# A step's eight logits and its unit first, its value products last, in a cross-attention of 6,272 keys

## The chip, the cores and the metric

The kernel runs on one core of a Trainium2 chip. The metric is the device time in microseconds (us) of one execution; lower is better. The core's engines work side by side, each through its own instructions in order, and wait for each other by semaphores: TensorE (PE, matrix products), VectorE (DVE), ScalarE (ACT), GpSimd (POOL) and SyncE (SP, which here issues DMAs). TensorE writes into PSUM, eight banks, which VectorE and ScalarE read.

## What is computed

One layer over 64 latent rows: cross-attention to 6,272 context rows, self-attention, and a mixture of experts. The change lies wholly in the cross-attention, whose core is, for 16 heads of 8 numbers, each split into two halves of 4:

```
q = layernorm(x) @ qw.T + qb;  k = ctx @ kw.T + kb;  v = ctx @ vw.T + vb
logits_1 = einsum('bhtd,bhsd->bhts', q1, k1) * SCALING
logits_2 = einsum('bhtd,bhsd->bhts', q2, k2) * SCALING
a1 = softmax(logits_1);  a2 = softmax(logits_2)      # over the 6,272 keys
out = einsum('bhts,bhsd->bhtd', a1 - lam * a2, v) * (1 - LAMBDA_INIT)
x = x + out @ out_proj_weight.T + out_proj_bias
```

The self-attention and the experts that follow (here "the tail") need the finished result.

## The kernel before

The 16 heads are worked off in eight **groups** of two heads. Within a group the two heads lie on the two halves of TensorE's 128 rows (`tile(s)`, 64 rows each), so a logit matmul uses one half of the array and one of each half can run together. The 6,272 keys are 49 tiles of 128, taken four at a time: a group has 13 **steps** p = 0 to 12 (`PAIRS`), of which the last holds a single tile.

A group goes over its keys twice.

- **Pass one, units of maxima.** `pass1` multiplies 448 keys with the queries, two matmuls, one for each half (L1042). VectorE reduces each result to a maximum (L930) and so frees one of the two PSUM buffers; unit n waits for the reduction of unit n - 2 (`p1_empty`). A group has 14 units. After the last one VectorE forms the negated maximum of the group.
- **The row of maxima.** `max_row` lays queries and negated maximum together in one entry of the ring (L1056, L1058); ScalarE copies it out as `qmax`, the queries of the second pass. All logits of a group need this copy.
- **Pass two, logits.** `logits` makes one 128 x 128 block (L1071). A step has eight: four blocks for each head, and each head's four fill one **entry** of the `ring`, three PSUM banks used in rotation (`RING = 3`). Before the first logit of an entry, `entry_free` waits until ScalarE has read the entry three places back. ScalarE reads an entry with one exponential of 128 x 512 into `probs` (L871) and counts up `ring_read`.
- **Value products.** `values` multiplies a step's exponentials with the values, four tiles in f32 (L1087), eight small matmuls for the last step of a group (L1094), and adds them up in one PSUM bank (`acc`). It waits until ScalarE has read the step's second entry. The first values of a group also wait until ScalarE has saved the sums of the group before (`save_sums`, L877).

The order of all this on TensorE is written out by hand in the loop over g and p in the tensor block. Before, a step in the middle of a group is issued as: two logits of the first entry, the values of an earlier step, the six other logits, a unit. The units run ahead of their group: each group issues the next group's, and the first few of the one after that. At the last step the row of maxima of the next group comes first, then the two logits of the single tile, the values, two units. ScalarE's order is fixed too: two exponentials a step, the copy of `qmax` ahead of the last step's pair, and the save of the sums after the second step's pair.

The keys of a group lie stacked in one of three SBUF buffers (`kst`). Those of group 2 come through DRAM (`kparts_dram`), those of later groups are fetched by SP when a buffer's last logits are out (L698). The last group has no units; the matmuls that fold the saved sums (`sums`, L387) stand there instead, one group a step.

Of the kernel before, what the change touches and what calls it, by code (L numbers as in the profile page):

```python
# [15 lines left out]
T = 64  # L16
S = 6272
D = 128
H = 16
HD = D // H  # L20
SUB = HD // 2
GROUPS = H // 2
# [7 lines left out]
U = 2 * CHUNKS  # L30
# [20 lines left out]
PAIRS = 13  # L51
# [2 lines left out]
RING = 3  # L54
PROBS = 8
KBUF = 3
AHEAD = 4
LAG = 2
FIRST_VALUES = 4
SPLIT1 = 4 * CK  # L60
PER_SLOT = 2 * PAIRS + 1
LAST_E = PER_SLOT * GROUPS - 1
# [35 lines left out]
def perceiver_layer(nc, a_in, ctx_in, b_in, w1_in, w2_in, d_in, bias_scratch, kparts_dram, out):  # L98
    with ExitStack() as ctx:
# [103 lines left out]
        def d_(k, n):  # L203
            return wd[0:n, D_AT[k][0]:D_AT[k][1]]
# [9 lines left out]
        b_in_s = sem("b_loaded")  # L214
        d_in_s = sem("d_loaded")
# [42 lines left out]
        p1_empty = sem("pass1_reduced")  # L258
        m_ready = sem("negmax_ready")
        ring_full = sem("ring_entry_full")  # L260
        ring_read = sem("ring_entry_read")
# [56 lines left out]
        rel_ps = sem("rel_in_psum")  # L318
# [6 lines left out]
        def entry(g, p, s):  # L325

            return PER_SLOT * g + 1 + 2 * p + s + (p == PAIRS - 1 and g < GROUPS - 1)

        def row_entry(g):

            return PER_SLOT * g - 2 if g else 0
# [9 lines left out]
        def bank(i):  # L341
            return p1[:, i // 2, i % 2, :] if i < 4 else ring[:, i - 4, :] if i < 7 else acc[:, :]
# [484 lines left out]
        def _(act):  # L827
# [53 lines left out]
            for g in range(GROUPS):  # L881
                for p in range(PAIRS):
                    if p == PAIRS - 1 and g < GROUPS - 1:
                        max_row(g + 1)
                    exponents(g, p)
                    if g == 0 and p < len(LATE_V):
                        t0, nt = LATE_V[p]
                        act.wait_ge(unit_full, len(UNITS) + p + 1)
                        save_values(t0, nt, bank(7)[:, 0:nt * D])
                    if g > 0 and p == 1:  # L890
                        save_sums(g - 1)
                    if g == GROUPS - 1 and p == 5:
                        act.wait_ge(lam_s, 2)
                        nc.scalar.activation(lame[:, :], lamd[:, :], ACT.Exp).then_inc(lam_e, 1)
# [101 lines left out]
        def _(pe):  # L996
# [49 lines left out]
            def max_row(g):  # L1046

                e = row_entry(g)
                if g == 0:
                    bank_read(pe, 4 + e % RING)  # L1050
                    pe.wait_ge(id16_done, 1)
                    pe.wait_ge(idm_done, 1)
                else:
                    pe.wait_ge(ring_read, e - RING + 1)
                dst = ring[:, e % RING, 0:COLS]
                pe.matmul(dst, ident16[:, :], qraw[:, g, :], start=True, stop=False, skip_group_check=True)  # L1056
                pe.wait_ge(m_ready, g + 1)
                pe.matmul(dst, negmax[:, g % 2, :], ident_m[:, :], start=False, stop=True,  # L1058
                          skip_group_check=True).then_inc(ring_full, 1)

            def entry_free(e):

                if e >= RING:
                    pe.wait_ge(ring_read, e - RING + 1)
                else:
                    bank_read(pe, 4 + e % RING)

            def logits(g, p, s, i):

                t = NT * p + i  # L1070
                return pe.matmul(ring[:, entry(g, p, s) % RING, COLS * i:COLS * i + COLS],  # L1071
                                 kst[tile(s), g % KBUF, P * t:P * t + P], qmax[tile(s), g % 2, :],
                                 start=True, stop=True)
# [58 lines left out]
            max_row(0)  # L1132

            issued = 1 + max(u for k, u in ORDER if k == "m")
            waiting, used = [], 0
            for g in range(GROUPS):
                for p in range(PAIRS):
                    if g == 0:
                        ready = 0 if p < FIRST_VALUES else min(2, p - LAG + 1 - used)
                        target = issued + 1 + (p % 4 == 3)  # L1140
                    else:
                        ready = (1, 1, 0, 2)[p] if p < 4 else 1
                        target = U * (g + 1) + AHEAD + (p + 1) * U // PAIRS
                    if p == 0:
                        pe.wait_ge(ring_read, row_entry(g) + 1)
                    if p == PAIRS - 1:
                        if g < GROUPS - 1:
                            max_row(g + 1)
                        for s in range(2):
                            entry_free(entry(g, p, s))  # L1150
                            logits(g, p, s, 0).then_inc(ring_full, 1)
                    else:
                        entry_free(entry(g, p, 0))
                        for i in range(2):
                            logits(g, p, 0, i)
                    if p not in (0, PAIRS - 1):
                        for _ in range(ready):
                            values(*waiting.pop(0))
                            used += 1
                    if p < PAIRS - 1:  # L1160
                        entry_free(entry(g, p, 1))
                        for s, i in ((1, 0), (0, 2), (1, 1), (0, 3)):
                            last = logits(g, p, s, i)
                        last.then_inc(ring_full, 1)
                        for i in (2, 3):
                            last = logits(g, p, 1, i)
                        last.then_inc(ring_full, 1)
                    if p in (0, PAIRS - 1):
                        for _ in range(ready):
                            values(*waiting.pop(0))  # L1170
                            used += 1
                    waiting.append((g, p))
                    if g == 0 and p < len(LATE_V):
                        t0, nt = LATE_V[p]
                        if p > 0:
                            pe.wait_ge(v_read, V_BLOCKS + p)
                        else:
                            bank_read(pe, 7)
                        project_values(t0, nt, bank(7))
                    while issued < min(target, U * GROUPS):  # L1180
                        pass1(issued)
                        issued += 1
                    if g == GROUPS - 1:
                        if p == 4:
                            pe.wait_ge(p1_empty, U * GROUPS)
                            pe.wait_ge(d_in_s, 16)
                            pe.matmul(bank(1)[0:H, 0:2 * T - 1], d_("table", 32), d_("onehot", 32),
                                      start=True, stop=True).then_inc(rel_ps, 1)
                            pe.wait_ge(b_in_s, 16)
                        if 5 <= p < 5 + GROUPS - 1:  # L1190
                            sums(pe, p - 5)
            while waiting:
                values(*waiting.pop(0))
            tail_pe(pe)
# [82 lines left out]
```

## Time and profile before

| what | us |
|---|---|
| runs: median (lowest to highest) of 3 | 209.85 (206.47 to 213.48) |
| the profiled execution, its own time | 206.92 |
| its span, first to last instruction | 205.1 |
| TensorE busy | 188.6 (92%) |
| VectorE busy | 146.9 (72%) |
| ScalarE busy | 134.5 (66%) |
| granted TensorE clock, mean | 0.999 of full speed |

The projections of keys, queries and values take the first 37 us, the eight groups run from there to 174.7 us, and the tail fills the last 30 us. A busy TensorE isn't necessarily a TensorE at its peak: matmuls are pipelined, so distances from start to start tell more than durations.

### The profile page before, as it was taken

The page shows a single profiled execution, that of the slowest core. Times are in us where ns is not written, and L with a number is a line of the kernel's source. Part 1 is how long each engine was busy: PE and PEld are TensorE (multiplying, and loading weights), DVE is VectorE, ACT ScalarE, POOL GpSimd, SP SyncE. Part 2 cuts the span into 40 slices and gives each one's busy share as a digit, 9 for nine tenths or more (in the row PEclk, how much of TensorE's full clock was granted, in tenths as well). Part 3 has the DMA queues.
Part 4 walks back from the last instruction along what each step waited for, and adds up shares of the span by engine and source line. Part 5 has one row for each costly group of instructions (what it writes and reads, how often), then busy time and mean ns, then how long its engine had stood idle before and what let it go on. Part 6 is the DMA issues. An engine that isn't in the chain of part 4 may idle for free.

```text
span 205.1 us, 5762 instructions
## 1 busy us (share of the span) xinstructions
PE 188.6 (92%) x2468; PEld 99.4 (48%) x2468; DVE 146.9 (72%) x202; ACT 134.5 (66%) x272; POOL 86.0 (42%) x80
## 2 busy tenths in 40 slices
PE   7999999889889989999989999998997999887993
PEld 2254668644344434444434444444443466554882
DVE  5459788699898989989979979998980010355373
ACT  2265544767778968968977986996898867122330
POOL 6465568002099999878999990000000000101000
PEclk9999999999999999999999999999999999999999
DMA  6953139993993162253353004000000020000000
GB/s 198 415 152 55 28 51 100 222 415 105 378 274 114 17 245 54 80 151 138 102 136 127 3 3 157 3 0 3 0 3 5 2 54 0 0 3 2 3 3 6
DMA packets 6073, 19.53 MB, mean 95 GB/s; under 512 B 1952, under 2 KB 2720, under 8 KB 5664
## 3 DMA queue, kind: packets, MB, share of 16 engines
q1 hardware_dynamic: 4528, 13.79, 22.7%
q0 software_dynamic: 1232, 4.46, 7.3%
q10 hardware_dynamic: 288, 0.92, 1.5%
q8 instruction: 19, 0.31, 0.7%
q14 instruction: 6, 0.05, 0.1%
HBM read 14.31 MB, written 3.25 MB: 86 GB/s over the span
## 4 chain that ended last, share of the span: by engine, by line
PE 65%; DMA 10%; ACT 7%; issue 7%; DVE 5%; SPq 4%; POOL 1%; POOLq 0%; ACTq 0%; DVEq 0%
PE acc L1087 21%; PE ring L1071 16%; PE p L1042 9%; ACT probs L871 6%; DMA key_parts<-kparts 6%; PE ring L1002 5%; SPq L698 3%; DVE mx L930 3%; DMA wa<-a_in 2%; PE p L387 2%; DMA kst<-key_parts 2%; PE p L409 2%; PE ring L409 1%; PE p L1002 1%; PE acc L409 1%
## 5 line engine op out<-in xcount | busy, mean ns | idle before, releaser
L930 DVE TENSOR_REDUCE mx<-p 128x2 f32<-128x896 f32 x112 | 119.0, 1089 | 13.8 <-PE p L1042 10.8
L871 ACT ACTIVATE probs<-ring 128x512 f32<-128x512 f32 (+1 forms) x208 | 108.4, 574 | 25.6 <-PE ring L1071 22.3
L1071 PE MATMUL ring<-qmax,kst 64*128 64x128 f16 x784 | 62.3, 219 | 4.7 <-ACT probs L871 4.1
L1087 PE MATMUL acc<-probs,vall 128*18 128x256 f32 x768 | 58.3, 385 | 0.4
L1071 PEld LDWEIGHTS ring<-qmax,kst 64*128 64x128 f16 x784 | 34.1, 94 | 49.1 <-ACT probs L871 41.7
L1042 PE MATMUL p<-kst,qraw 64*128 64x448 f16 x224 | 45.3, 353 | 2.8 <-DVE mx L930 1.9
L569 POOL TENSOR_TENSOR rstd<-veps,power 64x1 f32<-64x1 f32 x3 | 1.7, 557 | 67.6 <-DVE veps L577 65.3
L797 POOL TENSOR_SCALAR ctxT<-ctxT 128x1024 f32<-128x1024 f32 (+1 forms) x9 | 23.6, 2623 | 7.1 <-DMA ctxT<-w_in 6.6
L1042 PEld LDWEIGHTS p<-kst,qraw 64*128 64x128 f16 x224 | 15.9, 93 | 15.3 <-issue 5.6
L1087 PEld LDWEIGHTS acc<-probs,vall 128*18 128x18 f32 x768 | 14.3, 96 | 11.1 <-issue 1.5
L789 POOL DMA_DIRECT2D ctxT<-w_in x9 | 5.6, 619 | 16.7 <-DMA key_parts<-kparts 14.6
L1002 PE MATMUL ring<-ctxT,wk 128*128 128x448 f32 x24 | 11.6, 578 | 0.0
L801 POOL TENSOR_TENSOR kparts<-ctxT,kparts 128x1024 f16<-128x1024 f32 (+1 forms) x5 | 9.7, 1939 | 0.4
L844 ACT ACTIVATE kparts<-ring,bk 128x448 f16<-128x448 f32 x6 | 3.8, 633 | 7.9 <-PE ring L1002 7.8
L801 POOL TENSOR_TENSOR ctxT<-ctxT 128x1024 f16<-128x1024 f32 x4 | 8.5, 2135 | 0.3
L586 DVE RECIPROCAL rec<-p 128x16 f32<-128x16 f32 x1 | 0.3, 258 | 11.0 <-PE p L387 11.0
L942 DVE SCALAR_TENSOR_TENSOR kparts<-ring,bk,kparts 128x448 f16<-128x448 f32 x6 | 4.1, 682 | 5.0 <-ACT kparts L844 5.0
L763 POOL CAST kparts<-accs 128x448 f16<-128x448 f32 x7 | 3.9, 563 | 8.6 <-ACT accs L849 8.6
L1011 PE MATMUL acc<-wa,ctxT 128*128 128x128 f32 x50 | 7.2, 285 | 0.3 <-ACT vall L836 0.3
L765 POOL TENSOR_TENSOR kparts<-accs,kparts 128x448 f16<-128x448 f32 x7 | 7.2, 1035 | 0.6
L1011 PEld LDWEIGHTS acc<-wa,ctxT 128*128 128x128 f32 x50 | 6.3, 191 | 1.9 <-issue 1.1
L1011 PE MATMUL ring<-wa,ctxT 128*128 128x128 f32 x48 | 6.8, 286 | 0.0
(198 smaller groups left out, 168.7 us busy)
## 6 DMA issues: line engine op xcount, KB each, us to landing
kst<-key_parts SPq DMA_DIRECT2D x12, 392.0 KB, 4.3
ctxT<-w_in POOLq DMA_DIRECT2D x8, 512.0 KB, 4.5
ctxT<-ctx_in SPq DMA_DIRECT2D x5, 448.0 KB, 7.4
key_parts<-kparts SPq DMA_DIRECT2D x1, 1792.0 KB, 11.1
key_parts<-kparts SPq DMA_DIRECT2D x1, 1344.0 KB, 12.6
ctxT<-ctx_in ACTq DMA_DIRECT2D x2, 448.0 KB, 5.0
kst<-kparts SPq DMA_DIRECT2D x14, 56.0 KB, 2.2
wb<-b_in SPq DMA_DIRECT2D x1, 614.5 KB, 10.2
```

Of the source, the lines that this page charges most:

```text
L409: last = pe.matmul(out, w(wn), x(xn_), start=False, stop=True, skip_group_check=True)
L698: sp.dma_start(dst, src).then_inc(done, 16)
L765: nc.gpsimd.tensor_tensor(kparts[:, 1, k], kf[:, n % 2, :], kparts[:, 0, k], ALU.subtract).then_inc(klo_odd, 1)
L797: nc.gpsimd.tensor_scalar(w, w, WSCALE, None, ALU.mult).then_inc(w_scaled, 1)
L801: nc.gpsimd.tensor_tensor(part[:, 1, k0:k1], w, part[:, 0, k0:k1], ALU.subtract).then_inc(w_split, 1)
L871: nc.scalar.activation(probs[:, q % PROBS, s, 0:n, :], ring[:, e % RING, 0:n * COLS].rearrange("p (i n) -> p i n", n=COLS), ACT.Exp, scale ...
L930: nc.vector.tensor_reduce(mx[:, g % 2, :, u], p1[:, n % 2, :, 0:UK], AX.X, ALU.max).then_inc(p1_empty, 1)
L1002: pe.matmul(bank(UNIT_BANK[i])[:, 0:UK], wk16[:, :], ctxT[:, UK * u:UK * u + UK], start=True, stop=True).then_inc(unit_full, 1)
L1011: last = pe.matmul(dst[:, P * t:P * t + P], ctxT[:, k:k + P], a_("wv"), start=True, stop=True)
L1042: last = pe.matmul(p1[:, n % 2, s, 0:UK], qraw[tile(s), g, :], kst[tile(s), g % KBUF, UK * u:UK * u + UK], start=True, stop=True)
L1071: return pe.matmul(ring[:, entry(g, p, s) % RING, COLS * i:COLS * i + COLS], kst[tile(s), g % KBUF, P * t:P * t + P], qmax[tile(s), g % 2, :],
L1087: last = pe.matmul(sums_ps[row:row + 2 * VW, :, :], vall[:, t, g, :], probs[:, q % PROBS, :, i, :], start=(t < 4), stop=(t >= KT - 5), ski ...
```

## The change

Three things are moved; no matmul, exponential, reduction or DMA is added or taken away.

1. In a step, the eight logits are issued together, then the unit, then the values. Only in step 2 of a group (`CAUGHT_UP`) a step's values still stand between two and six logits.
2. At a group's end, one unit and one step's values stand between the next group's row of maxima and the two logits of the single tile; one unit follows these, and then come the next group's first logits. The values left over (two steps, one of them the small one) come after step 0's unit. How many units and values each step issues is now a table for the first, the middle and the last groups (`UNITS_AT`, `VALUES_AT`).
3. ScalarE saves a group's sums after the first step's exponentials of the next group, no longer after the second's. In the last group the sums of the groups before are folded one step earlier.

```diff
-AHEAD = 4
-LAG = 2
-FIRST_VALUES = 4
+CAUGHT_UP = 2
+FIRST_SUMS = 4
+UNITS_AT = ((1, 1, 1, 1, 1, 1, 2, 1, 1, 2, 1, 1), (1,) * 12, (0,) * 12)
...
-                    if g > 0 and p == 1:
+                    if g > 0 and p == 0:
                         save_sums(g - 1)
...
+                kind = 0 if g == 0 else 2 if g == GROUPS - 1 else 1
+                pe.wait_ge(ring_read, row_entry(g) + 1)
+                for p in range(PAIRS - 1):
+                    entry_free(entry(g, p, 0))
+                    for i in range(2):
+                        logits(g, p, 0, i)
+                    if g > 0 and p == CAUGHT_UP:
+                        next_values(1)
+                    entry_free(entry(g, p, 1))
+                    for s, i in ((1, 0), (0, 2), (1, 1), (0, 3)):
+                        last = logits(g, p, s, i)
+                    last.then_inc(ring_full, 1)
+                    for i in (2, 3):
+                        last = logits(g, p, 1, i)
+                    last.then_inc(ring_full, 1)
                     waiting.append((g, p))
+                    units(UNITS_AT[kind][p])
+                    if g == GROUPS - 1 and p == FIRST_SUMS - 1:
...
+                    elif g == GROUPS - 1 and FIRST_SUMS <= p < FIRST_SUMS + GROUPS - 1:
+                        sums(pe, p - FIRST_SUMS)
+                    next_values(VALUES_AT[kind][p])
...
+                if g < GROUPS - 1:
+                    max_row(g + 1)
+                    units(1)
+                next_values(1)
+                for s in range(2):
+                    entry_free(entry(g, PAIRS - 1, s))
+                    logits(g, PAIRS - 1, s, 0).then_inc(ring_full, 1)
+                waiting.append((g, PAIRS - 1))
+                if g == 0:
+                    next_values(1)
+                units(1)
```

In the rows of order below, a matmul's output and inputs stand with their size, and behind them the semaphores that it waits for: `ring_entry_read` is ScalarE's count of entries read, `pass1_reduced` VectorE's of units, `negmax_ready` the group's maximum, `sums_saved` the save. Line numbers after are two higher (L1073 logits, L1044 units, L1089 values).

TensorE, a step in the middle of group 4, before:

```order
L1071 MATMUL ring<-qmax,kst 128x128 [waits ring_entry_read]
L1071 MATMUL ring<-qmax,kst 128x128
L1087 MATMUL acc<-probs,vall 18x256 [waits ring_entry_read]
L1087 MATMUL acc<-probs,vall 18x256 x3
L1071 MATMUL ring<-qmax,kst 128x128 [waits ring_entry_read]
L1071 MATMUL ring<-qmax,kst 128x128 x5
L1042 MATMUL p<-kst,qraw 128x448 [waits pass1_reduced]
L1042 MATMUL p<-kst,qraw 128x448
```

TensorE, the same place after:

```order
L1073 MATMUL ring<-qmax,kst 128x128 [waits ring_entry_read]
L1073 MATMUL ring<-qmax,kst 128x128
L1073 MATMUL ring<-qmax,kst 128x128 [waits ring_entry_read]
L1073 MATMUL ring<-qmax,kst 128x128 x5
L1044 MATMUL p<-kst,qraw 128x448 [waits pass1_reduced]
L1044 MATMUL p<-kst,qraw 128x448
L1089 MATMUL acc<-probs,vall 18x256 [waits ring_entry_read]
L1089 MATMUL acc<-probs,vall 18x256 x3
```

The first two logits moved from ahead of the values to behind those of the step before, next to the six others; the values now follow a unit. Before, step p held the values of step p - 2; now it holds those of step p - 1, and between one step's unit and the next step's six logits the same values stand as before.

TensorE, the end of group 3 and the beginning of group 4, before:

```order
L1056 MATMUL ring<-qraw,ident 128x128 [waits ring_entry_read]
L1058 MATMUL ring<-ident_m,negmax 128x128 [waits negmax_ready]
L1071 MATMUL ring<-qmax,kst 128x128 [waits ring_entry_read] x2
L1087 MATMUL acc<-probs,vall 18x256 [waits ring_entry_read]
L1087 MATMUL acc<-probs,vall 18x256 x3
L1042 MATMUL p<-kst,qraw 128x448 [waits pass1_reduced]
L1042 MATMUL p<-kst,qraw 128x448
L1042 MATMUL p<-kst,qraw 128x448 [waits pass1_reduced]
L1042 MATMUL p<-kst,qraw 128x448
L1071 MATMUL ring<-qmax,kst 128x128 [waits ring_entry_read]
L1071 MATMUL ring<-qmax,kst 128x128
```

TensorE, the same place after:

```order
L1058 MATMUL ring<-qraw,ident 128x128 [waits ring_entry_read]
L1060 MATMUL ring<-ident_m,negmax 128x128 [waits negmax_ready]
L1044 MATMUL p<-kst,qraw 128x448 [waits pass1_reduced]
L1044 MATMUL p<-kst,qraw 128x448
L1089 MATMUL acc<-probs,vall 18x256 [waits ring_entry_read]
L1089 MATMUL acc<-probs,vall 18x256 x3
L1073 MATMUL ring<-qmax,kst 128x128 [waits ring_entry_read] x2
L1044 MATMUL p<-kst,qraw 128x448 [waits pass1_reduced]
L1044 MATMUL p<-kst,qraw 128x448
L1073 MATMUL ring<-qmax,kst 128x128 [waits ring_entry_read]
L1073 MATMUL ring<-qmax,kst 128x128
```

A unit and a step's values moved between the row and the single tile's two logits; one unit is left between these and the next group's first logits.

TensorE, a step of the last group, before:

```order
L1071 MATMUL ring<-qmax,kst 128x128 [waits ring_entry_read]
L1071 MATMUL ring<-qmax,kst 128x128
L1087 MATMUL acc<-probs,vall 18x256 [waits ring_entry_read]
L1087 MATMUL acc<-probs,vall 18x256 x3
L1071 MATMUL ring<-qmax,kst 128x128 [waits ring_entry_read]
L1071 MATMUL ring<-qmax,kst 128x128 x5
L387 MATMUL p<-wb,accs 128x9 [waits sums_saved]
L387 MATMUL p<-wb,accs 128x9
```

TensorE, the same place after:

```order
L1073 MATMUL ring<-qmax,kst 128x128 [waits ring_entry_read]
L1073 MATMUL ring<-qmax,kst 128x128
L1073 MATMUL ring<-qmax,kst 128x128 [waits ring_entry_read]
L1073 MATMUL ring<-qmax,kst 128x128 x5
L389 MATMUL p<-wb,accs 128x9 [waits sums_saved]
L389 MATMUL p<-wb,accs 128x9
L1089 MATMUL acc<-probs,vall 18x256 [waits ring_entry_read]
L1089 MATMUL acc<-probs,vall 18x256 x3
```

Here the values moved behind the folding matmuls, and the eight logits stand together.

## Rows read from the trace of the kernel before

**Rows 1.** The page's first part: busy us, share of the span, instructions.

```profile
PE 188.6 (92%) x2468; PEld 99.4 (48%) x2468; DVE 146.9 (72%) x202; ACT 134.5 (66%) x272; POOL 86.0 (42%) x80
```

**Rows 2.** ScalarE's timeline: start, us, line, xcount [idle before, releaser].

```profile
73.77 1.08 ACT L871 ACTIVATE probs<-ring 128x512 f32<-128x512 f32 x2 [1.04 <-PE ring L1071]
...
78.36 10.28 ACT L871 ACTIVATE probs<-ring 128x512 f32<-128x512 f32 x18 [0.53 <-PE ring L1071]
...
90.29 1.08 ACT L871 ACTIVATE probs<-ring 128x512 f32<-128x512 f32 x2 [1.05 <-PE ring L1071]
```

**Rows 3.** TensorE's timeline, two steps in the middle of a group.

```profile
101.39 0.34 PE L1071 MATMUL ring<-qmax,kst 64*128 64x128 f16 x5
101.51 0.35 PE L1042 MATMUL p<-kst,qraw 64*128 64x448 f16 x1
...
101.62 0.35 PE L1042 MATMUL p<-kst,qraw 64*128 64x448 f16 x1
101.70 0.27 PE L1071 MATMUL ring<-qmax,kst 64*128 64x128 f16 x2
101.90 0.63 PE L1087 MATMUL acc<-probs,vall 128*18 128x256 f32 x8
102.46 0.34 PE L1071 MATMUL ring<-qmax,kst 64*128 64x128 f16 x5
...
102.70 0.35 PE L1042 MATMUL p<-kst,qraw 64*128 64x448 f16 x1
102.91 0.28 PE L1071 MATMUL ring<-qmax,kst 64*128 64x128 f16 x2
103.13 0.63 PE L1087 MATMUL acc<-probs,vall 128*18 128x256 f32 x8
```

**Rows 4.** VectorE's timeline, one group from its start.

```profile
89.82 5.08 DVE L930 TENSOR_REDUCE mx<-p 128x2 f32<-128x896 f32 x5 [0.94 <-PE p L1042]
95.11 7.99 DVE L930 TENSOR_REDUCE mx<-p 128x2 f32<-128x896 f32 x7 [0.20 <-PE p L1042]
```

**Rows 5.** TensorE's timeline in the first group: eight logits, then a unit.

```profile
42.01 0.39 PE L1071 MATMUL ring<-qmax,kst 64*128 64x128 f16 x8
42.24 0.35 PE L1042 MATMUL p<-kst,qraw 64*128 64x448 f16 x2
```

**Rows 6.** TensorE's timeline at a group's end: row of maxima, small last values.

```profile
71.24 0.44 PE L1058 MATMUL ring<-ident_m,negmax 128*128 128x128 f32 x2
71.70 0.23 PE L1071 MATMUL ring<-qmax,kst 64*128 64x128 f16 x1
...
74.86 0.31 PE L1094 MATMUL acc<-probs,vall 128*18 128x64 f32 x8
```

**Rows 7.** The page's DMA issues: size, median us from issue to landing.

```profile
kst<-key_parts SPq DMA_DIRECT2D x12, 392.0 KB, 4.3
```

**Rows 8.** TensorE's timeline: wait for keys, first logits of groups 1 and 7, last values.

```profile
53.66 0.36 PE L1042 MATMUL p<-kst,qraw 64*128 64x448 f16 x2 [0.89 <-DMA kst<-key_parts]
...
57.07 0.39 PE L1071 MATMUL ring<-qmax,kst 64*128 64x128 f16 x8
...
155.75 0.40 PE L1071 MATMUL ring<-qmax,kst 64*128 64x128 f16 x8
...
174.34 0.29 PE L1094 MATMUL acc<-probs,vall 128*18 128x64 f32 x8
```

**Rows 9.** TensorE's timeline, a step of the last group.

```profile
163.29 0.28 PE L1071 MATMUL ring<-qmax,kst 64*128 64x128 f16 x2
163.50 0.63 PE L1087 MATMUL acc<-probs,vall 128*18 128x256 f32 x8
164.06 0.40 PE L1071 MATMUL ring<-qmax,kst 64*128 64x128 f16 x6
164.39 0.61 PE L387 MATMUL p<-wb,accs 128*128 128x9 f32 x4
164.93 0.28 PE L1071 MATMUL ring<-qmax,kst 64*128 64x128 f16 x2
```

More of the change, by code:

```diff
@@ L56 @@
 KBUF = 3
-AHEAD = 4
-LAG = 2
-FIRST_VALUES = 4
+CAUGHT_UP = 2
+FIRST_SUMS = 4
+UNITS_AT = ((1, 1, 1, 1, 1, 1, 2, 1, 1, 2, 1, 1), (1,) * 12, (0,) * 12)
+VALUES_AT = ((0, 0, 0, 0, 2, 2, 1, 1, 1, 1, 1, 0), (2, 0, 1, 1, 1, 1, 1, 1, 1, 1, 1, 0), (2, 0, 1, 1, 1, 1, 1, 1, 1, 1, 1, 0))
 SPLIT1 = 4 * CK
@@ L1134, in _ @@
             issued = 1 + max(u for k, u in ORDER if k == "m")
-            waiting, used = [], 0
-            for g in range(GROUPS):
[L1137 to L1171, printed above, removed]
-                    waiting.append((g, p))
@@ new lines, in _, with units, next_values @@
+            waiting, summed = [], 0
+            def units(n):
+                nonlocal issued
+                for _ in range(min(n, U * GROUPS - issued)):
+                    pass1(issued)
+                    issued += 1
+            def next_values(n):
+                for _ in range(n):
+                    values(*waiting.pop(0))
+            for g in range(GROUPS):
+                kind = 0 if g == 0 else 2 if g == GROUPS - 1 else 1
[13 more added lines that the diff above has]
+                    last.then_inc(ring_full, 1)
+                    waiting.append((g, p))
+                    units(UNITS_AT[kind][p])
+                    if g == GROUPS - 1 and p == FIRST_SUMS - 1:
+                        pe.wait_ge(p1_empty, U * GROUPS)
+                        pe.wait_ge(d_in_s, 16)
+                        pe.matmul(bank(1)[0:H, 0:2 * T - 1], d_("table", 32), d_("onehot", 32),
+                                  start=True, stop=True).then_inc(rel_ps, 1)
+                        pe.wait_ge(b_in_s, 16)
+                    elif g == GROUPS - 1 and FIRST_SUMS <= p < FIRST_SUMS + GROUPS - 1:
+                        sums(pe, p - FIRST_SUMS)
+                    next_values(VALUES_AT[kind][p])
@@ L1179, in _ @@
                         project_values(t0, nt, bank(7))
[L1180 to L1191, printed above, removed]
+                if g < GROUPS - 1:
[9 more added lines that the diff above has]
+                units(1)
             while waiting:
```

## The prediction

> **What bounds the kernel now.** I read the page's first part, then the timeline of each engine in the eight groups, and last the stretches where TensorE stands still. Below, L8 is a step's eight logit matmuls, L2 its first two and L6 the other six, P one unit of maxima (two matmuls), V one step's value products.
>
> TensorE is the busiest engine, 92% of the span [rows 1]. ScalarE shows what a group costs: its first pair of exponents starts at 73.77 us in one group and at 90.29 in the next, a period of 16.52 us [rows 2]. Nine steps of that period are one run of 18 exponents in 10.28 us, 1.14 us a step. The two that start the pattern stand alone, with 1.04 us of idle time ahead of the first [rows 2]. So there are two things to look for: why a step in the run takes 1.14 us, and what is lost around a group's end.
>
> The run: TensorE's steps alternate [rows 3]. From L6 at 101.39 the next L6 comes at 102.46, 1.07 us later. Then values at 101.90 and 103.13 lie 1.23 us apart: the second unit starts at 102.70 and L2 only at 102.91, where in the fast step 101.62 is followed by 101.70. The extra time is a wait for an exponent to free an entry of the three-entry ring. Two steps take 2.30 us, 1.15 each. This is a loop: L6 fills the ring, ScalarE reads two entries, only then may L2 start, V stands behind L2 and the next L6 behind V. VectorE isn't the limit: where nothing holds it back five reductions take 5.08 us; with one of 1.09, the start-to-start time is (5.08 - 1.09)/4 = 1.00 us, 14.0 us for a group's 14. In the run its seven take 7.99 us, 1.14 each, because TensorE supplies them so [rows 4].
>
> **The steady step.** No matmul is added or removed. L2 moves from ahead of V to behind it, beside its own L6, and P stands ahead of V where it stood ahead of L2. The new step is L8, P, V. Its three intervals:
> - L8 to P: 0.23 us, from 42.01 to 42.24, the one place before where eight logits go straight into a unit [rows 5]. L6 to P was 0.12 (101.39 to 101.51) [rows 3].
> - P to V never occurs before. From the first matmul of P to V is 0.39 us with L2 between (101.51 to 101.90); P to the next logits is 0.19 (101.51 to 101.70) [rows 3]. So P to V lies between 0.19 and 0.39. I take 0.33: with eight logits the two halves of the array end closer together, so that the unit's second matmul need not start 0.11 us after its first as at 101.51 and 101.62.
> - V to logits: 0.56 us, 101.90 to 102.46 [rows 3].
>
> The sum is 0.23 + 0.33 + 0.56 = 1.12 us; with 0.39 it is 1.18. The lower end is 1.07, the fast step of before, which issues the same matmuls without a wait. (0.19 would give 0.98, but the fast step says that this is out of reach.)
>
> One rule speaks for the upper end. TensorE: Matmul & The Clock Gate, section Part 3 (The mechanism), in the Trainium skill, says that a weight load overlaps running matmuls only when it targets other row groups; V's weights span all 128 rows, so they would wait for both halves of P. By that rule the step is 1.18 and the total some 4 us above my sum. The row agrees in part: the 0.39 already holds such a switch.
>
> Who waits: what L2 waited for (the exponents of the step before) V now waits for; it is the count that V names before too, where L2 ahead of it had waited already. Behind a waiting V on TensorE stand all the next step's logits. The loop after is 2.30 us, less the 0.22 between L2 and V (102.91 to 103.13), which no longer lies between ScalarE's release and V, plus 0.23 - 0.12 = 0.11 because the ring fills later when eight logits go first: 2.19 us for two steps, 1.10 each. That is just under 1.12, so TensorE, not the loop, should set the step, with nearly no margin.
>
> **The group's end.** The order changes from unit, row of maxima, last logits, V, two units, L8 to row, unit, V, last logits, unit, L8. One period, from L8 of step 0:
> - steps 0 and 3 to 10: 9 x 1.12 = 10.08;
> - the small last values, at most 0.31 [rows 6], taken as 0.25;
> - step 1, with no values behind it: 0.23 + 0.19 = 0.42;
> - step 2, with a V inside: 0.22 + 0.56 + 0.12 + 0.33 + 0.56 = 1.79;
> - step 11 and the end: 0.23 + 0.33 to the row, about 0.5 for the row (0.46 from its second matmul, 71.24 to 71.70 [rows 6]), 0.33 + 0.56 for unit and V, 0.2 for the last two logits, 0.19 to the next L8: 2.34.
>
> That is 14.9 us. Three units now fall within little more than 2 us there, and VectorE takes 1.00 us each; so the unit of the next step 0 must wait some 0.3 us. I carry 15.2 us, a gain of 1.32 us a group. It stays above VectorE's 14.0. ScalarE's save of the sums moves one step forward; it stands behind the last values, as V of step 0 now does, and two other steps' logits cover it, so I count nothing. If that cover is gone, V of step 0 waits a few tenths once a group.
>
> The keys of a later group are fetched once the last logits are out. V ahead of them delays that by 0.56 us. The transfer lands in 4.3 us [rows 7] and its first unit comes some eleven steps (12 us) later: hidden, with more than half to spare. SP issues it as before; POOL's queue is not touched.
>
> **The first group.** Nothing ahead of 53.66 us counts: there a unit waits for keys from DRAM [rows 8], and those leave with the projections, which don't change. TensorE arrives there sooner and waits longer. After the stall the new order has one V more left to do (0.56 us), since step 10's values follow its unit. Adding my intervals from 53.66 gives 57.4 for group 1's first logits, against 57.07 [rows 8]: a loss of about 0.3.
>
> **The last group.** It has no units. A step there takes 1.64 us, from 163.29 to 164.93: L2 0.21, V 0.56, L6 0.33, the summing matmuls 0.54 [rows 9], with TensorE never waiting. Putting L2 beside L6 removes the 0.21 and adds at most 0.11; I take 0.05, so 0.16 a step, 1.1 us for seven, with 0.2 for the ends: 1.3.
>
> **The sum.** Group 1 starts at 57.4; six periods of 15.2 are 91.2, less 0.7 (no backlog on VectorE in group 1, no units at group 6's end): the last group's L8 comes at 147.9 where it was 155.75 [rows 8]. That is 7.85 us; with 1.3 of the last group 9.1 in all. What follows 174.34 [rows 8] is the same work, shifted. The profiled execution took 206.92 us (span 205.1), so 197.8. The runs shown are 206.47, 209.85 and 213.48: the profiled one is near the fastest and 2.9 below their median. I give 197.8 on its basis and let the upper end of the range take that scatter. With steps of 1.07 it is 3.3 us less, 194.5; with 1.18, 4 us more, 201.8.
>
> **Rivals.**
> 1. *The wait only changes its name.* V waits for the exponents as L2 did and the step stays at 1.15 to 1.18. For it: the loop's margin is 0.02 us. Against it: 0.22 us do leave the loop. Only the group's end and the last group gain fully: 199.5 to 202, still faster. Chance 0.15.
> 2. *VectorE becomes the bound.* If the 1.14 us a reduction of the long run [rows 4] is its own rate and not TensorE's supply, 14 cost 16.0 us, the gain is 0.4 a group, and a unit that waits now stops V and the next L8 too. Total 206.92 - 6 x 0.4 - 1.3 + 0.3 = 203.5, within 2%. Against it: five at 1.00. Chance 0.10.
> 3. *Slower: the switch from unit to values.* P uses the two row halves apart, V the whole array with f32 weights, and some 73 steps now make that switch with no logits between. If it costs 0.33 + 9.1/73 = 0.46 us from the unit's start, all is given back; at 0.51 it is over 2% slower. At 0.6, say, the total is 0.27 x 73 - 9.1 = 10.6 above, 217. Against it: the longest such stretch seen is 0.39, with two logits in it. Chance 0.05.
> 4. *More than forecast.* The step is 1.07 or less and the end's waits vanish: 6 x 0.3 below 194.5, 192.5 to 194. Chance 0.10.
> 5. *It does not do what it says*: L8 still breaks in two if the second entry isn't free. That is rival 1's case, with its price.
>
> **The numbers.** My forecast has 0.60. The likeliest time is 197.8 us. The range 193.5 to 203 spans the bounds of the step and rival 1; outside lie most of rivals 2 and 3 and part of 4, under 0.2. What a measurement of this kernel can tell from no change is about 2%, 4.1 us. Faster by more: forecast, rivals 1 and 4, 0.85. Within 2%: rival 2, 0.10. Slower: rival 3, 0.05.
>
> **What would show it.** ScalarE's period between groups near 15.2 us; L8 to L8 in the run at 1.12 with every step alike, no longer alternating; TensorE's waits for exponents nearly gone in the run; P to V near 0.33; one short wait for a reduction per group, at step 0; group 1 starting near 57.4; last-group steps near 1.48. I am wrong if a unit waits in the run (rival 2), if V starts more than 0.45 us after its unit with no exponent ending then (rival 3), or if the stall at 53.66 moves.

## The result, and the profile after

| | before | after |
|---|---|---|
| median of four executions, us | 208.43 (206.47 to 213.48) | 195.32 (194.56 to 200.1) |
| profiled execution, us (span) | 206.92 (205.1) | 195.04 (193.2) |
| ratio after / before, 95% interval | | 0.943 (0.939 to 0.948) |
| a group's period, us | 16.52 | 14.89 |

Some executions of either kernel take several us longer at a lower granted clock (the changed one's 200.1 us at 0.982); the ratios, here and below, are of the others. The time fell by 5.7%, into the range; the profiled 195.04 us is 2.8 below the 197.8 that was forecast from the profiled execution before. TensorE is still the busiest engine, with the same matmuls in 11.9 us less. Its busy time of [rows 1] shrinks too, since short waits count as busy where they fall within the modelled duration of the matmul ahead: in [rows 3] the unit's half from 102.70 is counted to 103.05, though the next logits start only at 102.91.

```profile
PE 181.3 (94%) x2468; PEld 92.5 (48%) x2468; DVE 145.7 (75%) x202; ACT 135.2 (70%) x272; POOL 86.0 (44%) x80
```

ScalarE's timeline around a group's end answers to [rows 2] (start, duration, instruction, count, in brackets the idle time before it and its releaser):

```profile
86.81 1.08 ACT L873 ACTIVATE probs<-ring 128x512 f32<-128x512 f32 x2 [0.27 <-PE ring L1073]
87.83 0.37 ACT L879 COPY accs<-acc 128x256 f32<-128x256 f32 x1
88.19 11.10 ACT L873 ACTIVATE probs<-ring 128x512 f32<-128x512 f32 x20
...
101.70 1.08 ACT L873 ACTIVATE probs<-ring 128x512 f32<-128x512 f32 x2 [0.28 <-PE ring L1073]
102.72 0.37 ACT L879 COPY accs<-acc 128x256 f32<-128x256 f32 x1
```

From 86.81 to 101.70 is the period, 14.89 us. The idle times of 1.04 us ahead of a group's first pair of exponents and 0.53 ahead of its long run are gone: there is one pair after 0.27 us, the save, then 20 exponents without a gap, 11.10/10 = 1.11 us a step. Below, a period's length is read from one save to the next (87.83 to 102.72 here).

TensorE, two steps in the middle of a group, answers to [rows 3]:

```profile
107.09 0.40 PE L1073 MATMUL ring<-qmax,kst 64*128 64x128 f16 x8
107.32 0.36 PE L1044 MATMUL p<-kst,qraw 64*128 64x448 f16 x2
107.61 0.63 PE L1089 MATMUL acc<-probs,vall 128*18 128x256 f32 x8
108.17 0.40 PE L1073 MATMUL ring<-qmax,kst 64*128 64x128 f16 x7
108.40 0.35 PE L1044 MATMUL p<-kst,qraw 64*128 64x448 f16 x1
108.41 0.22 PE L1073 MATMUL ring<-qmax,kst 64*128 64x128 f16 x1
108.46 0.35 PE L1044 MATMUL p<-kst,qraw 64*128 64x448 f16 x1
108.74 0.63 PE L1089 MATMUL acc<-probs,vall 128*18 128x256 f32 x8
109.30 0.40 PE L1073 MATMUL ring<-qmax,kst 64*128 64x128 f16 x8
```

L8 to P 0.23, P to V 0.29 and 0.34, V to L8 0.56. The steps take 1.08 and 1.13 us in turn, 1.11 on average (1.15 before). In the longer one the unit's second matmul starts 0.06 us after its first. ScalarE's timeline, in two windows that show single exponentials, says why:

```profile
107.58 0.60 ACT L873 ACTIVATE probs<-ring 128x512 f32<-128x512 f32 x1
...
108.66 0.60 ACT L873 ACTIVATE probs<-ring 128x512 f32<-128x512 f32 x1
```

A step's second entry of the ring is free once ScalarE has read the first entry of the step before. The exponential from 107.58 is done at 108.18, just behind the first logit at 108.17; so the second head's logits start late, and with them the unit's second half and V. The exponential from 108.66 is done at 109.26, ahead of the logits at 109.30, and nothing is held up. TensorE's order alone costs 0.23 + 0.29 + 0.56 = 1.08 us, and the ring adds 0.06 to every second step.

TensorE from step 11 of one group to step 1 of the next; [rows 6] had its row of maxima:

```profile
113.73 0.40 PE L1073 MATMUL ring<-qmax,kst 64*128 64x128 f16 x8
113.97 0.36 PE L1044 MATMUL p<-kst,qraw 64*128 64x448 f16 x2
114.26 0.23 PE L1058 MATMUL ring<-qraw,ident 128*128 128x128 f16 x1
114.32 0.44 PE L1060 MATMUL ring<-ident_m,negmax 128*128 128x128 f32 x2
114.70 0.36 PE L1044 MATMUL p<-kst,qraw 64*128 64x448 f16 x2
114.99 0.63 PE L1089 MATMUL acc<-probs,vall 128*18 128x256 f32 x8
115.55 0.23 PE L1073 MATMUL ring<-qmax,kst 64*128 64x128 f16 x2
115.62 0.35 PE L1044 MATMUL p<-kst,qraw 64*128 64x448 f16 x2
115.81 0.80 PE L1073 MATMUL ring<-qmax,kst 64*128 64x128 f16 x8
116.51 0.36 PE L1044 MATMUL p<-kst,qraw 64*128 64x448 f16 x2
116.81 0.63 PE L1089 MATMUL acc<-probs,vall 128*18 128x256 f32 x8
117.25 0.29 PE L1096 MATMUL acc<-probs,vall 128*18 128x64 f32 x8
117.48 0.40 PE L1073 MATMUL ring<-qmax,kst 64*128 64x128 f16 x8
```

One long wait is left: step 0's unit comes 0.70 us after its logits (115.81 to 116.51) instead of 0.23. The rows of the weight loads (PEld) and of VectorE at that place say for whom:

```profile
116.20 0.22 PEld L1073 LDWEIGHTS ring<-qmax,kst 64*128 64x128 f16 x6 [0.30 <-ACT probs L873]
```

```profile
98.48 14.76 DVE L932 TENSOR_REDUCE mx<-p 128x2 f32<-128x896 f32 x14
...
115.37 1.08 DVE L932 TENSOR_REDUCE mx<-p 128x2 f32<-128x896 f32 x1
```

Six of the eight logits wait for the exponential of the single tile, which frees their entry. The reduction that the unit at 116.51 needs (the last row) ends at 115.37 + 1.08 = 116.45, later still, and the unit starts 0.06 us behind it: first the exponential holds the logits, then the reduction holds the unit. And VectorE, which had gaps of 0.94 and 0.20 us in [rows 4], has one row for all 14 reductions of a group, 14.76 of 14.89 us: it looks like a bound, which experiment 4 tests.

The anchors of [rows 8] and the step of the last group of [rows 9], TensorE's timeline:

```profile
53.00 0.36 PE L1044 MATMUL p<-kst,qraw 64*128 64x448 f16 x2 [0.99 <-DMA kst<-key_parts]
...
56.59 0.39 PE L1073 MATMUL ring<-qmax,kst 64*128 64x128 f16 x8
...
145.37 0.69 PE L1073 MATMUL ring<-qmax,kst 64*128 64x128 f16 x8
...
150.35 0.40 PE L1073 MATMUL ring<-qmax,kst 64*128 64x128 f16 x8
150.68 0.61 PE L389 MATMUL p<-wb,accs 128*128 128x9 f32 x4
151.22 0.63 PE L1089 MATMUL acc<-probs,vall 128*18 128x256 f32 x8
151.78 0.40 PE L1073 MATMUL ring<-qmax,kst 64*128 64x128 f16 x8
...
162.45 0.30 PE L1096 MATMUL acc<-probs,vall 128*18 128x64 f32 x8
```

They divide the 11.88 us between the two profiled executions. The stall ends 0.66 earlier (53.66 to 53.00). From there to group 1 it is 3.59 after 3.41: 0.18 lost. From group 1's first logits to the last group's, 88.78 after 98.68: 9.90 gained. The last group to its small values, 17.08 after 18.59: 1.51 gained. After that both run 30.8 us to the span's end. The sum is 0.66 - 0.18 + 9.90 + 1.51 = 11.89.

### The profile page after: what moved, and what is told of

Its sections match the earlier page's. It is cut to its first block, busy times and chain, and to the rows that moved or that the text cites. A ratio compares the mean times of both kernels' runs of the same rounds, so it can differ in the third digit from the quotient of the medians.

```text
span 193.2 us, 5762 instructions
## 1 busy us (share of the span) xinstructions
PE 181.3 (94%) x2468; PEld 92.5 (48%) x2468; DVE 145.7 (75%) x202; ACT 135.2 (70%) x272; POOL 86.0 (44%) x80
## 4 chain that ended last, share of the span: by engine, by line
PE 71%; DMA 11%; issue 6%; SPq 4%; ACT 3%; DVE 2%; POOL 1%; POOLq 0%; DVEq 0%; ACTq 0%
PE acc L1089 25%; PE ring L1073 16%; PE p L1044 10%; DMA key_parts<-kparts 7%; PE ring L1004 6%; SPq L700 3%; ACT probs L873 2%; PE p L389 2%; DMA wa<-a_in 2%; PE p L411 2%; DMA kst<-key_parts 2%; PE ring L411 1%; PE ring L1060 1%; PE p L1004 1%; PE acc L411 1%
## 5 line engine op out<-in xcount | busy, mean ns | idle before, releaser
L932 DVE TENSOR_REDUCE mx<-p 128x2 f32<-128x896 f32 x112 | 117.8, 1088 | 5.4 <-PE p L1044 4.0
L1089 PE MATMUL acc<-probs,vall 128*18 128x256 f32 x768 | 59.8, 385 | 0.5 <-ACT probs L873 0.3
L1073 PE MATMUL ring<-qmax,kst 64*128 64x128 f16 x784 | 46.2, 219 | 1.5 <-ACT probs L873 0.4
L1073 PEld LDWEIGHTS ring<-qmax,kst 64*128 64x128 f16 x784 | 26.8, 94 | 41.7 <-ACT probs L873 27.5
L1044 PE MATMUL p<-kst,qraw 64*128 64x448 f16 x224 | 41.9, 352 | 1.5 <-DMA kst<-key_parts 1.0
L1089 PEld LDWEIGHTS acc<-probs,vall 128*18 128x18 f32 x768 | 13.3, 96 | 19.6 <-ACT probs L873 14.9
L1044 PEld LDWEIGHTS p<-kst,qraw 64*128 64x128 f16 x224 | 13.2, 94 | 8.3 <-issue 3.0
```

The lines of the kernel that those rows point to most:

```text
L932: nc.vector.tensor_reduce(mx[:, g % 2, :, u], p1[:, n % 2, :, 0:UK], AX.X, ALU.max).then_inc(p1_empty, 1)
L1044: last = pe.matmul(p1[:, n % 2, s, 0:UK], qraw[tile(s), g, :], kst[tile(s), g % KBUF, UK * u:UK * u + UK], start=True, stop=True)
L1089: last = pe.matmul(sums_ps[row:row + 2 * VW, :, :], vall[:, t, g, :], probs[:, q % PROBS, :, i, :], start=(t < 4), stop=(t >= KT - 5), ski ...
```

## The experiments

The theory: a step costs what TensorE's own order costs, 1.11 us, and the rest of the gain is the group's end, where the late row, units and save had each stood behind something. The rivals: VectorE sets the new period; the exponents, through the ring, set it; only one of the three moves matters. "Period" and "last group" are the distances between saves. The kernel before had medians of 208.42 us beside experiments 1 to 4 and 207.15 beside 5 to 8.

**1. The step order undone**, end and save kept.

```diff
-VALUES_AT = (... (2, 0, 1, 1, 1, 1, 1, 1, 1, 1, 1, 0), (2, 0, 1, 1, 1, 1, 1, 1, 1, 1, 1, 0))
+VALUES_AT = (... (2, 0, 0, 0, 0, 0, 0, 0, 0, 0, 0, 0), (2, 0, 0, 0, 0, 0, 0, 0, 0, 0, 0, 0))
-                    if g > 0 and p == CAUGHT_UP:
+                    if g > 0 and p >= CAUGHT_UP:
```

> The changed kernel, but in groups 1 to 7 the values stand between two and six logits again (from step 2 on); the group's end and the save stay as changed. Theory (the two logits ahead of the values cost 0.22 us inside the loop of ring, exponents and values): the step in the run goes from 1.11 back to 1.15 us and the last group's from 1.43 to 1.64: 8 x 0.045 x 6 + 7 x 0.21 = 3.7 us more than the changed kernel's 195.0, 198.7. Rival (the order within the step is nearly the whole gain, the group's end changed little): 203 or more.

199.96 us, 0.965 of before (0.957 to 0.973). Two saves of ScalarE's timeline:

```profile
104.30 0.37 ACT L879 COPY accs<-acc 128x256 f32<-128x256 f32 x1
...
119.62 0.37 ACT L879 COPY accs<-acc 128x256 f32<-128x256 f32 x1
```

The period is 15.34 on average (here 15.32), 0.45 above the changed kernel's; the last group takes 17.42 for 15.79. Of the 5.1 us between the profiled executions (200.13 and 195.04), 2.4 lie in the groups, 1.6 in the last group and 0.3 at the start; 0.7 lies in the tail, where the granted clock averaged 0.93 between 165 and 190 us, and isn't the order's. So the step order is worth about 4 us here.

**2. The group's end undone**, steps and save kept.

```diff
                     max_row(g + 1)
+                if g == 0:
                     units(1)
-                next_values(1)
+                    next_values(1)
                 for s in range(2):
...
+                next_values(1)
                 waiting.append((g, PAIRS - 1))
-                if g == 0:
-                    next_values(1)
-                units(1)
+                units(1 if g == 0 else 2)
```

> The changed kernel, but in groups 1 to 7 the end is in the old order: row of maxima, last two logits, values, two units, then the next group's logits. Theory (the two units in a row wait for VectorE ahead of the next group's logits, and ScalarE stands idle): 0.3 to 0.5 us a group at six ends, 197 to 198, and ScalarE's idle time ahead of a group's first exponents back near 1 us. Rival (the end's order is free, since VectorE and ScalarE have slack there): 195.0 within 0.5.

Median 203.46 us (201.43 to 206.32), too scattered for a ratio; the profiled execution took 201.43. TensorE and VectorE at a group's end:

```profile
103.12 0.23 PE L1073 MATMUL ring<-qmax,kst 64*128 64x128 f16 x1 [0.26 <-ACT probs L873]
...
105.39 0.36 PE L1044 MATMUL p<-kst,qraw 64*128 64x448 f16 x2 [0.78 <-DVE mx L932]
```

```profile
104.24 6.12 DVE L932 TENSOR_REDUCE mx<-p 128x2 f32<-128x896 f32 x6 [1.31 <-PE p L1044]
```

The period is 16.01, 1.12 more: over twice what I expected. (The rows are of the one group with a longer period, 16.29; in the others VectorE's idle time is 1.03 us and the unit's wait the same 0.78.) ScalarE's idle time ahead of a group's first exponents is 1.04 us again, as expected. The single tile's two logits wait for ScalarE with nothing between them and the row, so the units behind them come late; VectorE stands idle, then has three units to do, and step 0's unit waits 0.78 for it with values and logits behind it. The unit and the values moved in between do two things: they fill TensorE's wait and feed VectorE.

**3. The save undone**, steps and end kept.

```diff
-                    if g > 0 and p == 0:
+                    if g > 0 and p == 1:
                         save_sums(g - 1)
```

> The changed kernel, but ScalarE saves a group's sums after the second step's exponents again. Theory: step 0's values, which now come at step 2, wait for the save, some 0.9 us later than now, and the next logits stand behind them: 0.9 x 7 = 6 us, 200 to 201.5. Rival (the save was covered by other steps' logits, as the prediction counted it): at most 1 us, 195 to 196.

Median 206.57 us, the profiled execution 204.61; 0.989 (0.983 to 0.995): most of the gain is lost by one line. TensorE, then ScalarE, in step 2:

```profile
92.04 0.63 PE L1089 MATMUL acc<-probs,vall 128*18 128x256 f32 x8 [1.29 <-ACT accs L879]
```

```profile
91.52 0.38 ACT L879 COPY accs<-acc 128x256 f32<-128x256 f32 x1
92.99 1.08 ACT L873 ACTIVATE probs<-ring 128x512 f32<-128x512 f32 x2 [1.09 <-PE ring L1073]
```

The values wait 1.29 us for the save; then ScalarE waits 1.09 for the logits that stand behind those values. The period is 16.22, 1.33 more where I expected 0.9. (Another 0.8 us or so of the total is the tail, at a granted clock of 0.93.)

**4. Is VectorE the bound?** Each reduction reads half.

```diff
-                nc.vector.tensor_reduce(mx[:, g % 2, :, u], p1[:, n % 2, :, 0:UK], ...
+                nc.vector.tensor_reduce(mx[:, g % 2, :, u], p1[:, n % 2, :, 0:UK // 2], ...
```

> The changed kernel with each reduction reading only the first half of its unit's keys (224 of 448 columns for each head; the other half is left out of the maxima): VectorE's work falls by about half. Theory (TensorE sets the period of 14.9 us, VectorE only follows): 194 to 195, at most 0.2 us a group less. Rival (VectorE's chain of 14 reductions, 14.76 us in a period of 14.89, is the bound now): 2 to 5 us less, 190 to 193, with a period of 14.5 or less.

196.64 us, 0.952 (0.948 to 0.956). VectorE's timeline, in the long run of steps:

```profile
98.18 0.63 DVE L932 TENSOR_REDUCE mx<-p 128x2 f32<-128x448 f32 x1 [0.51 <-PE p L1044]
```

A reduction takes 0.63 instead of 1.09 us, VectorE waits about half a microsecond for every unit, and the period is 14.85: 0.04 less. VectorE's unbroken row in the changed kernel is supply by TensorE, as in [rows 4], and it is not the bound. That the total isn't lower has another reason, in TensorE's timeline and in its granted clock (in the second fence, one microsecond's window: the third number from the end):

```profile
53.67 0.36 PE L1044 MATMUL p<-kst,qraw 64*128 64x448 f16 x2 [2.18 <-DMA kst<-key_parts]
...
56.28 1.06 PE L1089 MATMUL acc<-probs,vall 128*18 128x256 f32 x8
```

```profile
56.00:57.00 1.00, 1.00 (x10) 0.16 (x8) 0.60 (x1) 0.26 (x2) 0.17 (x1) 0.50 1.24 410
```

TensorE stands 2.18 us at the wait for keys instead of 0.99: it comes there 0.53 us earlier (the logits ahead of the wait start at 51.09 for 51.62), and the keys are there 0.67 later (53.67 for 53.00). Then the granted clock is 0.51, 0.50 and 0.50 in the three microseconds from 55 and 0.78 in the next, and a V takes 1.06 us instead of 0.63.

**5. Do the exponents set the step?** Each step's values one step later.

```diff
-VALUES_AT = (... (2, 0, 1, 1, 1, 1, 1, 1, 1, 1, 1, 0), (2, 0, 1, 1, 1, 1, 1, 1, 1, 1, 1, 0))
+VALUES_AT = (... (2, 0, 0, 1, 1, 1, 1, 1, 1, 1, 1, 1), (2, 0, 0, 1, 1, 1, 1, 1, 1, 1, 1, 1))
```

> The changed kernel with the values one step later from step 2 on (those of step p - 2 behind step p's unit; one step's values more ahead of the row of maxima), so that their exponents have long been read. Theory A (in the run the values still wait a little for the exponents just before them; 11.5 us of such waits stand against weight loads): the step goes from 1.11 to 1.08 us, 8 x 0.03 x 6 = 1.4 us less, 193.6. Theory B (TensorE's own order of matmuls sets 1.11 and the waits are only nominal): 195.0 within 0.5, or more if the later row of maxima costs.

198.21 us, 0.962 (0.955 to 0.970). In the run, logits start at 107.05, 108.12, 109.26, 110.34 and 111.48: the same alternating steps of 1.08 and 1.14, although each V now reads exponents that are a step older. So V's wait for its exponents doesn't set the step. It doesn't follow that TensorE's order sets the whole 1.11: the wait of the second entry, which this edit leaves alone, is here too (an exponential from 107.54 is done at 108.14, behind the logit at 108.12). That wait is read from the rows; no run took it away. The period is 15.37, 0.48 more. The place that one V left early in the group gains nothing, as six logits now wait 0.39 us for ScalarE there (at 105.97). The loss is at the end: the row of maxima stands behind one more V, and ScalarE waits ahead of the single tile (0.41 in the changed kernel):

```profile
102.16 0.45 ACT L873 ACTIVATE probs<-ring 128x128 f32<-128x128 f32 x2 [0.74 <-PE ring L1073]
```

**6. Values ahead of the unit**, so that the loop through the ring binds.

```diff
+                    first = g > 0 and CAUGHT_UP <= p
+                    if first:
+                        next_values(VALUES_AT[kind][p])
                     units(UNITS_AT[kind][p])
...
-                    next_values(VALUES_AT[kind][p])
+                    if not first:
+                        next_values(VALUES_AT[kind][p])
```

> The changed kernel with the unit behind the values from step 2 of groups 1 to 7 on: eight logits, values, unit. Theory (loop: the values stand right behind the next step's logits, wait for the exponents, and the unit then delays the next logits by 0.2 us): two steps take 1.6 + 0.56 + 0.2 = 2.37 us, 1.19 each in place of 1.11, 8 x 0.08 x 6 = 3.8 more, 199. Rival (the same matmuls, and the switch from unit to values is saved): 195 or less.

Median 202.46 us, the profiled execution 202.14; 0.980 (0.974 to 0.987). Values in TensorE's timeline, and the unit behind the row of maxima:

```profile
103.37 0.36 PE L1044 MATMUL p<-kst,qraw 64*128 64x448 f16 x2 [0.34 <-DVE mx L932]
...
107.95 0.63 PE L1089 MATMUL acc<-probs,vall 128*18 128x256 f32 x8
...
109.06 0.63 PE L1089 MATMUL acc<-probs,vall 128*18 128x256 f32 x8
...
110.33 0.63 PE L1089 MATMUL acc<-probs,vall 128*18 128x256 f32 x8
```

Steps of 1.11 and 1.27 us, 1.19 on average, as the loop theory had said; with the unit ahead, it fills the time in which V would wait. The period is 16.21, 1.32 above the changed kernel's: 0.75 of it in steps 2 to 10, 0.10 in step 0, and 0.47 from step 11 to the end, where the unit behind the row now waits 0.34 us for VectorE (first line). That last part was not in my figure for the total, about 199.

**7. An attempt to gain more**: two units of the first group moved behind the stall of 53 us.

```diff
-UNITS_AT = ((1, 1, 1, 1, 1, 1, 2, 1, 1, 2, 1, 1), (1,) * 12, (0,) * 12)
+UNITS_AT = ((1, 1, 1, 1, 1, 1, 2, 1, 1, 2, 0, 0), (1,) * 12, (0,) * 12)
-                    units(UNITS_AT[kind][p])
+                    units(2 if g in (1, 2) and p == 5 else UNITS_AT[kind][p])
...
-                    units(1)
+                    if g > 0:
+                        units(1)
...
-                units(1)
+                units(1 if g else 2)
```

> The changed kernel, but what is left of group 0 (step 10's values, step 11's logits, the row of maxima, step 12) is issued ahead of the unit that waits for group 2's keys; the two units then missing are made up in groups 1 and 2, one each. Theory (the stall for those keys is a fixed point, and work ahead of it is free): group 1's first logits come 1.5 to 2 us earlier, of which the extra units cost up to 0.5: 193 to 194. Rival (VectorE, idle in the stall, has the same 14 units ahead of it and becomes the bound in group 1): 195 to 196.

195.95 us, 0.952 (0.942 to 0.962): not told apart from the changed kernel, so inconclusive. In the profiled execution the keys landed only at 55.71, after a transfer of 7.1 us (3.8 in the changed kernel), and the granted clock fell to 0.50 here too, from 58 to 60 us. Group 1's first logits still came 0.49 us earlier than in the changed kernel (56.10 for 56.59), but the next two periods took 16.38 and 15.45 us.

**8. The step order alone**, in the kernel before, from a group's step 4 on.

```diff
-                    if p not in (0, PAIRS - 1):
+                    if p not in (0, PAIRS - 1) and (g == 0 or p < 4):
...
+                    if g > 0 and 3 <= p <= PAIRS - 3:
+                        values(*waiting.pop(0))
+                        used += 1
```

> The kernel before with one part of the change alone: from step 4 of groups 1 to 7 on, eight logits first, then the unit (in group 7 the folding matmuls), then the values. The group's end and the save are as before. Theory (the two logits cost 0.22 us inside the loop): 1.15 goes to 1.11 in 8 steps of six groups and 1.64 to 1.43 in seven, 3.7 us less than the kernel before: 203.2 against its 206.9, and a period near 16.1. Rival (the wait only changes its name): 205.4, the last group's gain alone.

Median 205.19 us; the profiled execution took 202.92, 4.0 less than the kernel before; 0.986 (0.976 to 0.995). The run has the new steps (logits at 77.90, 78.98, 80.12, 81.20: 1.08 and 1.14); the period is 16.22 against 16.52, and the last group takes 14.89 against 16.25. That is 6 x 0.30 + 1.36 = 3.2 us; the other 0.8 is the wait for keys, which ended at 52.82 for 53.66 here. The steps alone gain about what the theory says (3.7), and no more.

**Together.** Alone the steps save 0.30 us a period (from step 4 on), inside the changed kernel 0.45 (from step 2 on). The whole saves 1.63. Undoing the end costs 1.12, undoing the save 1.33: the single losses add up to 2.90, more than the whole. End and save are links of one chain (row, copy, last logits, exponents, save, values, logits); either one left late takes back most of what the other gives. With the steps alone (experiment 8) the period is 16.22, with steps and end but the old save (experiment 3) 16.22 too, with steps and save but the old end (experiment 2) 16.01, with all three 14.89.

## Why the prediction was right, and where its sizes were off

- **The step** (forecast 1.12, range 1.07 to 1.18) measured 1.11, but partly by luck. L8 to P 0.23 and V to L8 0.56 were exact; P to V is 0.29 where nothing is held up, not 0.33, so TensorE's order alone takes 1.08. The loop through the ring, forecast at 2.19 us for two steps, takes 2.21 (107.09 to 109.30). The prediction let TensorE set the step "with nearly no margin"; the rows show the margin on the other side, and the loop sets it. For the same reason one of its signs failed: the steps still alternate.
- **The rule on weight loads.** V's load (second row) starts 0.33 us after that of the unit's last half (first row), in the changed kernel's weight loads:

```profile
108.41 0.09 PEld L1044 LDWEIGHTS p<-kst,qraw 64*128 64x128 f16 x1
108.74 0.13 PEld L1089 LDWEIGHTS acc<-probs,vall 128*18 128x18 f32 x8 [0.24 <-ACT probs L873]
```

  V thus starts about when the unit's matmuls end (108.46 + 0.35, an end that the profile models). That fits the statement of TensorE: Matmul & The Clock Gate, section Part 3 (The mechanism), in the Trainium skill, that a load overlaps only matmuls on other row groups. Within V the trace does not agree: its eight loads, all on 128 rows, take 0.13 us together from 108.74 on (second row), while its matmuls on the same rows run to 109.37 (108.74 + 0.63). The price that I had worked out by the rule, a step of 1.18, is refuted by 1.11: from the unit's first matmul to V it is 0.29 us when the halves start together and 0.34 when they start 0.06 apart. The releaser named here is no evidence for ScalarE: experiment 5, with older exponents, has the same 0.24 us under the same name.
- **Rival 1**, the wait that only changes its name, is out at its price of 1.15 to 1.18 by the step of 1.11, and experiment 5 rules out V's wait. The loop behind it is real: experiment 6 measured it at 1.19 us a step once V stands first. What is left of it is **rival 5**, eight logits that break in two at the second entry: 0.06 us in every second step, and once a group, at step 0, 0.80 us for eight logits in place of 0.40.
- **Rival 2**, VectorE, is out by experiment 4 (0.04 us). **Rival 3**, the costly switch from unit to values, is out by the rows: at most 0.34, and its point was 0.46. **Rival 4** named the right side, by a little, but not the cause: the step isn't 1.07 and a wait is left at the end.
- **The group's end** is where the forecast of 15.2 was too high. By pieces, forecast and measured: step 0 with the small values and the wait 1.67 and 1.67; step 1 0.42 and 0.42; step 2 1.79 and 1.86; steps 3 to 10 8.96 and 8.86; step 11 and the end 2.34 and 2.08. That last term was mis-sized: between the row's first matmul and the unit 0.44 for 0.5, from the last logits to the unit 0.07 for 0.2, and twice 0.29 for 0.33. It is 0.26 of the 0.29 that a period was off, and six periods make 1.7 of the 2.8 us; most of the rest is the first group and the end of its stall, 0.8.
- **The wait at step 0** came at its place, but larger and mostly by another name. I had the unit wait 0.3 for VectorE; it comes 0.47 late (0.70 for 0.23). The logits ahead of it wait for the exponential of the single tile, and only then does the reduction hold the unit. In experiment 4, with reductions of half the time, V comes 0.83 us after step 0's first logits (103.00 to 103.83) instead of 0.92 in the same group (101.00 to 101.92): VectorE has about 0.1 of the wait, ScalarE the rest. That the piece came out at 1.67 as forecast is chance: V and the small values took 0.67 (116.81 to 117.48) for 0.56 + 0.25.
- **The save**, costed at nothing: true, but only because it moved. It is done at 102.72 + 0.37 = 103.09, ahead of step 2's V at 103.24. I had put "a few tenths" on losing its cover; experiment 3, where it stays late, shows 1.3 us a group.
- **The first group** lost 0.18 for 0.3. The stall ended at 53.00 and not at 53.66, but not by the order: experiment 8 issues the first group in the old order and has it end at 52.82, and experiment 4 in the new order at 53.67. These 0.66 us are scatter, and helped the total by chance, though a stall that moves was named as a sign of being wrong.
- **The last group** gained 1.51 for 1.3, its step being 1.43 (150.35 to 151.78) for 1.48.
- **The tail** was, as said, the same work shifted: 30.8 us both times.

Not settled: what the step would be with a fourth entry in the ring (1.08 us is my estimate from the rows), and why a transfer of keys took 7.1 us in experiment 7.

## What to carry to other kernels

When two engines feed each other through a small ring, put the work that needs no answer (here the unit) between what fills the ring and what waits for its contents, and price the order by adding start-to-start intervals from the trace, and the loop through the ring beside it. Here the two were 1.08 and 1.11 us, and the larger one is the step. At a seam between stages, price the moves as one chain: three moves that save 1.63 us together cost 0.45, 1.12 and 1.33 when each is undone alone. An engine's unbroken row is only a suspicion that it is the bound; halving its work tells.

## What the runs showed of the hardware

After a wait of 2.18 us for keys TensorE ran on at a granted clock of 1.00 for about 1.3 us, then at 0.50 (its level of 1.2 GHz) for some 3 us, and a V took 1.06 us instead of 0.63; after a wait of 0.99 us in the changed kernel and of 1.14 in experiment 1 the clock stayed at 1.00. Experiment 7 fell to 0.50 after two waits of 0.81 and 0.78 us. That the waiting is the cause was not tested apart. Here a faster stage ahead of a transfer gained nothing: the wait grew, and the stretch behind it took 1.4 us longer (from the wait's end to group 1's first logits 5.01 us, 53.67 to 58.68, for 3.59).
